# A 5x5 depthwise convolution on the tensor engine: nine products over 63 columns a patch become eight over 49

### What does this kernel compute?

```python
def cga(x, qkv_w, qkv_bn, qdw_w, qdw_bn, attn_bias, proj_w, proj_bn):     # x: patches, 128, 7, 7
    ...
    q, k, val = (f[:, :, :KD], f[:, :, KD:2 * KD], f[:, :, 2 * KD:])      # KD = 16, NH = 4
    q = bn(dwconv(q.reshape(Bw, NH * KD, H, W), qdw_w, 2), qdw_bn).reshape(Bw, NH, KD, H, W)
    qf = q.reshape(Bw, NH, KD, N)
    ...
    attn = jnp.einsum('bhcn,bhcm->bhnm', qf, kf) * KD ** (-0.5) + bias[None]
    attn = jax.nn.softmax(attn, axis=-1)
    out = jnp.einsum('bhdm,bhnm->bhdn', vf, attn).reshape(Bw, NH * DV, H, W)
    return pw(jax.nn.relu(out), proj_w, proj_bn)
```

### Which lines change?

The four copies in `stacked` are shifted by other offsets, (0,0), (0,2), (2,3) and (3,0) in rows and columns, and eight products, starting at eight places, take the 25 taps between them in place of nine; a tap that two products could reach has its weight in one of them and zero in the other. Each product reads only the 7x7 inner places of its patches, through a pattern with one more level, and writes 49 columns a patch instead of 63; `q` has 49 columns a patch, and ACT copies that many.

```diff
-QROW = PITCH * WS
+ROW_LENGTH = WS + 4
...
-PASSES = 9
+COPIES = ((0, 0), (0, 2), (2, 3), (3, 0))
+STARTS = ((0, 0), (0, 1), (0, 2), (1, 0), (1, 1), (1, 2), (2, 0), (2, 1))
+PASSES = len(STARTS)
...
-        q = sb("q", [P, SLOTS * QROW + 2])
+        q = sb("q", [P, SLOTS * WIN + 64 - WIN])
...
-                for k, offset in enumerate((0, 1, WS + 4, WS + 5)):
+                for k, (dy, dx) in enumerate(COPIES):
+                    offset = dy * (WS + 4) + dx
...
-                    part = slice(4 * j * QROW, min(4 * j + 4, SLOTS) * QROW)
+                    part = slice(4 * j * WIN, min(4 * j + 4, SLOTS) * WIN)
...
+            def taps_of(a, slot, count, dy, dx):
+                at = stacked[:, a, slot * PITCH + dy, dx:dx + WS]
+                return bass.AP(at.tensor, at.offset, [at.ap[0], (PITCH * ROW_LENGTH, count), (ROW_LENGTH, WS), (1, WS)])
+
...
-                    rows, end = 4 * j * PITCH, min(4 * j + 4, SLOTS) * PITCH
-                    for t in range(PASSES):
-                        dy, dx = (2 * k for k in divmod(t, 3))
+                    count = min(4, SLOTS - 4 * j)
+                    for t, (dy, dx) in enumerate(STARTS):
                         for a in range(4):
-                            last = pe.matmul(to[a * DH:(a + 1) * DH, 0:(end - rows) * WS], tap_products[:, t, a, :],
-                                             stacked[:, a, rows + dy:end + dy, dx:dx + WS], start=(t == 0), stop=(t == PASSES - 1),
+                            last = pe.matmul(to[a * DH:(a + 1) * DH, 0:count * WIN], tap_products[:, t, a, :],
+                                             taps_of(a, 4 * j, count, dy, dx), start=(t == 0), stop=(t == PASSES - 1),
                                              skip_group_check=True)
...
-                            last = pe.matmul(to[64 * g:64 * g + 64, c:c + HEADS * WIN], q[:, slot * QROW:slot * QROW + 64],
+                            last = pe.matmul(to[64 * g:64 * g + 64, c:c + HEADS * WIN], q[:, slot * WIN:slot * WIN + 64],
```

More of the change, by code:

```diff
@@ L1325, in conv_phase @@
         pad = sb("pad", [P, TT, ROW])
-        zero = [xp[:], xw[:], x3[:], stacked[:], qp[:], q[:, SLOTS * QROW:], keys[0][:], keys[1][:], values[:], prob[:], gshift[:, 1:2]]
+        zero = [xp[:], xw[:], x3[:], stacked[:], qp[:], q[:, SLOTS * WIN:], keys[0][:], keys[1][:], values[:], prob[:], gshift[:, 1:2]]
         ZEROED, LOADED = len(zero) + 2, 11 * 16
@@ L2070, in conv_layout @@
     of_qdw = bn[:, :, BN.index("qdw")]
-    tap_sets = np.zeros((C, 9, 4), np.float32)
+    tap_sets = np.zeros((C, PASSES, 4), np.float32)
+    taken = {}
+    for t, (row, column) in enumerate(STARTS):
+        for k, (dy, dx) in enumerate(COPIES):
+            if row + dy < 5 and column + dx < 5:
+                taken.setdefault((row + dy, column + dx), (t, k))
+    assert len(taken) == 25
     for a in range(4):
         bn[:, :, BN.index(f"qdw_quarter{a}")] = np.tile(of_qdw[a * dv:(a + 1) * dv], (4, 1))
[L2074 to L2078, removed]
+        for (row, column), (t, k) in taken.items():
+            tap_sets[k * dv:(k + 1) * dv, t, a] = qtaps[a * dv:(a + 1) * dv, 5 * row + column]
     taps = np.stack([get("dw0_w").reshape(C, 9), get("dw1_w").reshape(C, 9)], 1)
```

### What does the profiler show before the change?

One profiled execution on the slowest core, in us unless ns is written; L12 is line 12 of the kernel. 1 busy time (PEld: TensorE's weight loads), 2 busy tenths in 40 slices (PEclk: granted clock), 3 DMA queues, 4 the chain that ended last, 5 costly groups with the idle time before them and its releaser, 6 DMA issues. The chain is left out here.

```text
span 3748.6 us, 76712 instructions
## 1 busy us (share of the span) xinstructions
PE 3103.8 (83%) x29428; PEld 2368.4 (63%) x29428; DVE 2722.6 (73%) x5210; ACT 2198.8 (59%) x3568; POOL 704.1 (19%) x760
## 2 busy tenths in 40 slices
PE   3798888889757588888888888889888883999994
PEld 2565665656446367677677667677676772777773
DVE  4778787787544367887888888888888883776674
ACT  2455555555444367666667766667666661777670
POOL 1000000000011100212112212112212203566661
PEclk8999999999877789999999999999999996999995
DMA  2355463544458799999999999999999993777776
GB/s 59 111 176 146 145 190 111 184 131 154 155 208 316 235 354 368 363 372 370 360 373 368 380 369 366 363 370 377 369 373 378 366 339 118 245 252 256 251 228 270
DMA packets 290943, 1023.22 MB, mean 273 GB/s; under 512 B 51620, under 2 KB 57520, under 8 KB 281574
## 3 DMA queue, kind: packets, MB, share of 16 engines
q1 hardware_dynamic: 273382, 985.62, 74.7%
q0 software_dynamic: 17280, 33.87, 2.4%
HBM read 486.25 MB, written 489.85 MB: 260 GB/s over the span
## 5 line engine op out<-in xcount | busy, mean ns | idle before, releaser
L954 ACT ACTIVATE att_skewed<-att_skewed,att_neg_max 128x1024 f32<-128x1024 f32 x512 | 589.0, 1150 | 422.7 <-DVE att_neg_max L1095 422.4
L1095 DVE CUSTOM_DVE_ANT_0 att_skewed<-att_score_ps,att_skewed 128x1024 f32<-128x1024 f32 x512 | 625.5, 1222 | 124.5 <-issue 107.3
L1211 PE MATMUL att_turn_ps<-att_ident,att_skewed 128*128 128x128 f32 x4096 | 577.8, 286 | 142.2 <-ACT att_skewed L954 140.8
L1211 PEld LDWEIGHTS att_turn_ps<-att_ident,att_skewed 128*128 128x128 f32 x4096 | 471.4, 145 | 324.1 <-ACT att_skewed L954 302.9
L945 ACT ACTIVATE att_rows<-att_wide_ps 128x1152 f32<-128x1152 f32 x512 | 573.3, 1120 | 128.2 <-PE att_wide_ps L1175 127.8
L1103 DVE COPY att_turned<-att_turn_ps 128x1024 f32<-128x1024 f32 x512 | 624.7, 1220 | 10.5 <-PE att_turn_ps L1211 9.8
L1175 PE MATMUL att_wide_ps<-att_ps,att_qs 98*128 98x128 f32 (+3 forms) x1920 | 435.3, 348 | 23.6 <-DVE att_token L987 17.1
L909 POOL DMA_INDIRECT expert_rows<-att_expert_rows,att_place x256 | 247.9, 968 | 814.2 <-DVE att_place L1053 727.3
L1203 PE MATMUL att_score_ps<-att_ks,att_qs 96*128 96x512 f32 x1024 | 368.9, 442 | 35.9 <-DVE att_neg_max L1095 33.2
L1175 PEld LDWEIGHTS att_wide_ps<-att_ps,att_qs 98*128 98x128 f32 x1920 | 311.0, 201 | 77.3 <-issue 33.2
L155 POOL DMA_INDIRECT expert_parts<-exp_parts,exp_rows x284 | 299.1, 1053 | 206.9 <-ACT exp_parts L186 140.9
(11 more groups left out here) (263 smaller groups left out, 5193.8 us busy)
## 6 DMA issues: line engine op xcount, KB each, us to landing
skewed_rows<-att_rows SPq DMA_DIRECT2D x512, 576.0 KB, 7.1
att_skewed<-skewed_rows SPq DMA_DIRECT2D x512, 512.0 KB, 7.4
expert_rows<-conv_pad SPq DMA_DIRECT2D x144, 520.0 KB, 11.1
exp_weights<-split_weights SPq DMA_DIRECT2D x71, 1028.0 KB, 6.9
att_qs<-queries SPq DMA_DIRECT2D x192, 128.0 KB
att_ks<-keys SPq DMA_DIRECT2D x192, 128.0 KB
exp_rows<-expert_rows SPq DMA_DIRECT2D x71, 260.0 KB, 3.0
sum_part<-expert_parts SPq DMA_DIRECT2D x32, 512.0 KB, 7.5
```

The costliest lines, as they stand in the source:

```text
L954: act.activation(skewed[r % RING][:], skewed[r % RING][:], ACT.Exp, bias=neg_max[:, k:k + 1], scale=-1.0, accum_out=sums[:, k:k + 1]).then ...
L1095: dve.tensor_tensor_reduce(skewed[r % RING][:], score_ps[:], skewed[r % RING][:], -SCALE, 3.0e38, ALU.add, ALU.min, neg_max[:, k:k + 1]).t ...
L1211: last = pe.transpose(turn_ps[:, t * P:(t + 1) * P], skewed[r % RING][:, t * P:(t + 1) * P], ident[:])
```

### How fast was the old version?

| | before |
|---|---|
| median of 3 runs | 3750.76 us (3747.4 to 3750.81) |
| profiled execution | 3750.45 us, span 3748.6 us |
| PE busy | 3103.8 us (83%) |
| DVE busy | 2722.6 us (73%) |
| ACT busy | 2198.8 us (59%) |
| line 1900, first and last start | 75.6 and 974.3 us |
| granted clock of PE, mean of the span | 0.917 |

### What happened to the run time?

Run time went down by 1.6%.

The changed kernel took 3701.24 us (median of four runs, 3680.11 to 3703.86) against 3750.78 us before (median of four, 3747.4 to 3751.89): 49.5 us less. The ratio on record is 0.9844 with a 95% interval of 0.982 to 0.9869; it is not the quotient of the two medians, which is 0.9868. The same holds for the ratios further down. The profiled execution has a span of 3697.8 us.

What follows compares the result with a forecast made beforehand. The prediction took per-image work shared by PE and DVE to bound the convolution stage, with PE's convolution time on it. Saving 3.9 us for 15 images, 58.5 us, gave 3692 us, range 3680 to 3710 us.

Steps and rivals of the forecast that it cites:

- the ring: Convolution stage: work PE and DVE share per image; PE 86 to 87% busy in two stretches, DVE waiting 8.32 us.
- Time follows columns: Convolution products on PE: about 0.218 ns per column above 3.5 ns, so 13.9 us per image before, 9.8 us after.
- Of 4.1 us, 3.9 us reach the ring: Convolution stage: PE saves 4.1 us per image, of which 3.9 us was taken as gain for each of 15 images.
- the scalar engine is late by half a microsecond but catches up: ACT's keys before the convolution's tiles: about half a microsecond late, but hidden still starts when line 1846 ends.
- Fifteen turns of 3.9 us make 58.5 us: Convolution stage over 15 images: 15 x 3.9 = 58.5 us saved in the whole kernel.
- nothing sure for the first image: First image: no sure gain, as its convolution may hide behind the vector convolution of the second image.
- If the extra level of the pattern made a column twice as dear, 3815 us: Moving operand's four-level pattern: 192 records at about 89 ns, 17.1 against 12.6 us, about 3815 us; slower given 0.02.
- PE waits for the copies four times: PE's waits for the shifted copies: only four, expected in the start; copies as many and nearly as large as before.

### Why was the prediction right in its size, and what in it missed?

The forecast was 3692 us, from 3750.76 us less 58.5 us; measured were 3701.24 us, and 3703.94 us when the same kernel was run again. Both lie in the range of 3680 to 3710 us.

The main cause of the gain: PE streams fewer columns on the ring of work of each image. The convolution's share of PE's time fell from 13.73 us per image (12.48 us ahead of the feed-forward network's first product and 1.25 us behind it) to 9.70 us (8.77 + 0.93), and 3.70 us of that came off the wait of the vector engine, which closes the ring (8.38 to 4.68 us). With 49 columns and nine products PE needed 10.85 us and the kernel took 3709.05 us; with eight products and 63 columns it needed 12.22 us and took 3736.18 us; the kernel before took 3755.86 us beside them. Both follow the number of columns.

Point by point:

- **Time follows columns; a record of 196 columns costs 46 ns, one of 49 columns 14 ns, so 9.8 us per image.** Right: 45.7 ns (8.77 us / 192), 14.5 ns (0.93 us / 64) and 9.70 us. The slope between the two is 0.21 ns per column with four groups side by side, so 0.85 ns within a group, at a granted clock of 1.00 (2.4 GHz) in this stretch. By the Trainium skill, page "TensorE: Matmul & The Clock Gate", section "Wait — 56ns, not 53.3ns?", N columns take N / 2.4 GHz and about 2.5 ns more at full clock, so 0.42 ns a column (an estimate from that page's figure); the measured 0.85 ns is about twice that for each record. The same section has starts never closer than about 25 ns; here 64 records take 14.5 ns each, so for products in four column groups the measurement decides.
- **Of 4.1 us, 3.9 us reach the ring; the scalar engine is late by half a microsecond but catches up.** The catching up is right, the 3.9 us are a little high: 3.70 of 4.03 us reach the vector engine. The part that is lost is that of the convolution's last chunk, 0.32 us. This chunk runs between the two feed-forward products, and from the start of the first of them to the start of the second it takes 5.08 us before and 5.09 us after, because the second waits for a tile that the scalar engine makes from the first. So the last chunk was never on the ring. With 49 columns alone and with eight products alone it was the same: the vector engine's wait fell by what the chunks ahead of the first product lost (2.65 and 1.39 us) within 0.01 us.
- **Fifteen turns of 3.9 us make 58.5 us, with nothing sure for the first image.** The sum was met by luck, as three errors nearly cancel. The fifteen turns, each from the first scores of one image to those of the next, gained 57.0 us, 3.8 us each. The first image gained some 4.1 us as well: the first scores start at 98.2 to 99.0 us in three traces before and at 93.9 and 94.9 us in two after. The last scores start some 61 us earlier (977.6 to 978.7 us before; 917.7 and 916.2 us after), and about 2 us of that are lost again by the block's last product. That product starts at 1028.1 us before (mean of three traces) and 969.1 us after (mean of two): 59.0 us.
- The 3.8 us of a turn are more than the 3.70 us at the vector engine, and the clock makes the difference. Turns with the same mean granted clock differ by 3.7 us: 58.5 to 59.0 us before and 54.9 to 55.3 us after at 0.94, 59.4 to 59.5 us and 55.8 us at 0.91. But of the twelve turns between the third and the fifteenth image three or four had 0.91 before, and two after. The convolution itself had 1.00 in all of these turns, before and after.
- **Unspoken: everything behind the block keeps its time.** This is neither shown nor refuted. The medians fell by 49.5 and 51.9 us, 7 to 10 us less than the block gained. But the two ratios with their intervals make 49 to 67 us and 39 to 60 us, and 59.0 us lies in both. The 50 executions of the unchanged kernel on record average 3754.4 us (3739.01 to 3770.21 us) and the eight of the changed one 3701.2 us (3680.11 to 3715.42 us), 53.2 us apart, with an uncertainty of some 8 us (an estimate from these spreads). With 49 columns alone the block ended 47.7 us earlier and the median fell by 46.8 us, with eight products alone 20.8 and 19.7 us. So whether a few us are really lost behind the block stays open.
- The traces cannot settle that. The first pair seems to: the projection phase took 209.8 us after and 202.0 us before. But the changed kernel took 202.1 us there in its second trace, and the unchanged one 205.3 and 207.5 us in two more. From the block's last product to the end, the unchanged kernel needed 2719.6, 2737.1 and 2740.3 us, the changed one 2726.8 and 2736.5 us; the two longest belong to executions of 3766.1 and 3770.21 us, well above that kernel's median, so the means of the traces are not those of the kernels. The attention phase varies most, 1786.7 to 1803.1 us in the same unchanged code. There the busy share of the DMA engines is 1.01 in the windows from 1500 to 3000 us, and the vector engine's waits for one transfer (`att_skewed` from `skewed_rows`, at line 1094) add up to 121 us in the two traces with the shorter phase and to 125 to 129 us in the three with the longer one; what sets the rest of the difference is not shown.
- **If the extra level of the pattern made a column twice as dear, 3815 us.** It didn't: 252 columns through the old pattern cost 57.8 ns and 196 columns through the new one 45.5 to 45.7 ns, in the ratio of the columns within 2%. (The sum itself is a little low: 17.1 less 12.6 us in 15 turns are 67.5 us, so about 3818 us.)
- **PE waits for the copies four times, and these waits lie in the start.** The place is right: PE's waits were 13.7 + 4.6 us before and 14.1 + 4.7 us after, all in the first turns. There are two, as the view counts each once for PE and once for its weight loads.

### What carries over to other kernels?

Where an engine's records run back to back, fit their time at two widths that the profile already shows and price the new width from that line; here it gave the cost of a record within 4%. Count only the records that stand on the ring: a stretch that lies between a product and the wait for what another engine makes of it gave nothing here (0.32 us per image). Then look at what else must be done before the same tile is free again: after this change the scalar engine's 9.0 us of key copies end just where the convolution does, and leaving out half of the remaining products took another 4.47 us of work off PE but only 0.31 us off the vector engine's wait. And compare the phase that was changed by its own start and end times: within the block two traces of one kernel agree within 4 us, while the whole program differs by 20 us or more for reasons that the change has no part in.

### What did the runs show that I had not expected?

- The unchanged kernel's time is less firm than its first executions made it look: 3747.4 to 3751.89 us in the first four, 3739.01 to 3770.21 us over the 46 later executions of it beside the changed kernel and the experiments.
- The two halves of the change are worth more alone than together: 10.85 and 12.22 us of PE time are 2.88 and 1.51 us under the 13.73 us before, in sum 4.39 us, against 4.03 us for both. The savings multiply: 21% and 11% less make 9.66 us, and 9.70 us were measured.
- The granted clock can take back what a ring has gained. With half of the eight products left out most turns were 0.2 to 0.3 us shorter than in the changed kernel, but two had a mean granted clock of 0.88 and took 57.2 us instead of some 55 us, so that the turns from the second to the fifteenth image took 719.2 us in sum against 718.2 and 717.3 us.
